# Typed pass of a graph network: the sum by nodes made from three bf16 parts, one turn later

**Trace summary.** One profiled execution on the slowest core, in us unless ns is written; L12 is line 12 of the kernel. 1 busy time (PEld: TensorE's weight loads), 2 busy tenths in 40 slices (PEclk: granted clock), 3 DMA queues, 4 the chain that ended last, 5 costly groups with the idle time before them and its releaser, 6 DMA issues. The chain is left out here.

```text
span 11377.3 us, 144952 instructions
## 1 busy us (share of the span) xinstructions
PE 6901.3 (61%) x52956; PEld 5305.9 (47%) x52956; DVE 6785.1 (60%) x8156; ACT 2828.3 (25%) x2654; POOL 6379.9 (56%) x6717
## 2 busy tenths in 40 slices
PE   9955555555555555699999998334443444344435
PEld 4433333333333333599989998333333333333334
DVE  5488888888888888422232223555555555555555
ACT  4333333333433333300000001112211211121112
POOL 4377777777777777100000000677777777777775
PEclk9967677677777767899999999666666666666667
DMA  9933333333333333599979997444444444444442
GB/s 385 396 119 131 132 128 128 128 128 128 128 131 133 129 128 127 185 371 370 370 276 370 369 370 260 119 106 106 111 106 106 107 110 106 106 108 109 106 106 71
DMA packets 480426, 2020.11 MB, mean 178 GB/s; under 512 B 193465, under 2 KB 246136, under 8 KB 354776
## 3 DMA queue, kind: packets, MB, share of 16 engines
q1 hardware_dynamic: 205304, 1283.59, 32.4%
q0 software_dynamic: 206272, 317.25, 11.7%
q10 hardware_dynamic: 68768, 418.23, 10.0%
HBM read 1385.92 MB, written 632.61 MB: 177 GB/s over the span
## 5 line engine op out<-in xcount | busy, mean ns | idle before, releaser
L1305 POOL DMA_INDIRECT big<-Pd,mt x3223 | 3041.2, 944 | 1170.8 <-issue 944.5
L433 POOL DMA_INDIRECT big<-Yd,ix x3223 | 3041.3, 944 | 1012.5 <-issue 981.9
L532 PE MATMUL ps<-ring 128*128 128x490 bf16 x3223 | 1409.5, 533 | 1774.5 <-DVE ring L470 1759.4
L467 DVE TENSOR_TENSOR ring<-ps,vw 128x2940 bf16<-128x2940 f32 (+1 forms) x516 | 1725.4, 3344 | 399.0 <-PE ps L534 399.0
L532 PEld LDWEIGHTS ps<-ring 128*128 128x128 bf16 x3223 | 408.9, 127 | 2565.9 <-DVE ring L470 1371.0
L1334 DVE TENSOR_TENSOR ps<-ps,big 128x1024 f32<-128x1024 f32 x403 | 481.9, 1226 | 1696.9 <-DMA big<-Pd,mt 1696.9
L1441 PE MATMUL ps<-idt,total 128*128 128x128 f32 x135 | 63.9, 474 | 2146.6 <-DVE total L1347 2146.6
L554 ACT ACTIVATE Z<-ps 128x1470 bf16<-128x1470 f32 (+1 forms) x584 | 797.0, 1399 | 1243.6 <-PE ps L534 1243.6
L554 ACT ACTIVATE big<-ps 128x1470 bf16<-128x1470 f32 (+1 forms) x576 | 785.0, 1398 | 1219.0 <-PE ps L534 1219.0
L671 PE MATMUL ps<-big,cb 128*128 128x192 bf16 x12642 | 1065.5, 246 | 0.0
L671 PEld LDWEIGHTS ps<-big,cb 128*128 128x128 bf16 x12642 | 1036.4, 98 | 11.5
(11 more groups left out here) (215 smaller groups left out, 11980.0 us busy)
## 6 DMA issues: line engine op xcount, KB each, us to landing
Yd<-big SPq DMA_DIRECT2D x196, 1024.0 KB, 8.8
Aj<-Z SPq DMA_DIRECT2D x65, 3062.5 KB, 9.9
big<-Aj SPq DMA_DIRECT2D x130, 1531.2 KB, 8.4
cb<-Aj ACTq DMA_DIRECT2D x130, 1531.2 KB, 8.4
Aj<-big SPq DMA_DIRECT2D x64, 3062.5 KB, 9.9
cb<-Aj SPq DMA_DIRECT2D x128, 1531.2 KB, 8.3
Z<-Aj ACTq DMA_DIRECT2D x128, 1531.2 KB, 8.6
dr<-in_dstr SPq DMA_DIRECT2D x135, 1152.0 KB, 7.3
```

The source lines that it names most:

```text
L433: e.indirect_dma_start(gv[j][:, k, 0:64], None, table, bass.IndirectOffsetOnAxis(ap=ix[j][:, k:k + 1], axis=0)).then_inc(sm[f"g{j}"], 16)
L467: nc.vector.tensor_tensor(one[r][:, 0:m, :], bc_t(iof, m, W * NT), bc_f(vw[j][:, k], m, W * NT), ALU.is_equal)
L532: nc.tensor.matmul(PS[q][:, 0:W * NT], olo[r][:, c, :], one[r][:, c, :], start=True, stop=False)
L1305: e.indirect_dma_start(gv[j][:, k, :], None, Pd, bass.IndirectOffsetOnAxis(ap=mt[j][:, k:k + 1], axis=0)).then_inc(sm[f"g{j}"], 16)
```

**Starting point.**

| | before |
|---|---|
| median of the timed runs | 11379.33 us |
| the profiled execution's own time | 11379.2 us |
| its span | 11377.3 us |
| PE, DVE, ACT, POOL busy, share of the span | 61%, 60%, 25%, 56% |
| granted TensorE clock, 2000 to 3000 us | 0.70 |
| busy in 2000 to 3000 us: PE, DVE, ACT, POOL | 549.00, 828.62, 393.03, 755.90 us |

**Task.**

```python
W = jnp.einsum('rb,bio->rio', comp, basis)          # 64 relations, 64x64 each
msg = node_feats[src] * norm
seg = etype.astype(jnp.int32) * N + dst
s = jax.ops.segment_sum(msg, seg, num_segments=R * N).reshape(R, N, -1)
h = jnp.einsum('rni,rio->no', s, W) + bias
...
x = _layernorm(x + _L0_gnn_ref(x, src, dst, edge_type_64, edge_weight1, ...))
```

**Change tried.** The gathered rows lie in `gv` with 64 columns. After the weighting, ACT copies them to bf16 (`high`), DVE subtracts this part (`rest`), ACT copies the remainder to bf16 (`middle`), and DVE subtracts again into bf16 (`low`). The three parts and their columns of ones and zeros lie in `parts`. The one-hot `oh` is bf16, and PE multiplies it as weights with 195 columns of parts in each chunk (`agg`). DVE adds the three sums (`add_parts`), PE transposes the total (`turned_sum`), and DVE adds it into `acc`. Parts and sum of a block are made in the turn after its weighting. POOL starts the gathers of a block once the low part of the block two before is made, and its 13th gather waits for the sum of the block before.

```diff
--- before.py
+++ after.py
@@ -365,9 +365,13 @@
 
             def loc(name, shape, dt=F32):
                 return s.enter_context(nc.sbuf_tensor(name, shape, dt))
-            gv = [big[:, KA * 65 * j:KA * 65 * (j + 1)].rearrange("p (k f) -> p k f", f=65) for j in range(2)]
-            o0, o1 = KA * 130, KA * 130 + KA * P
-            oh = big[:, o0:o1].rearrange("p (k n) -> p k n", n=P)
+            F, FP = 65, 196
+            gv = [big[:, KA * 64 * j:KA * 64 * (j + 1)].rearrange("p (k f) -> p k f", f=64) for j in range(2)]
+            o0, o1 = KA * P, KA * P + KA * P // 2
+            oh = big[:, o0:o1].bitcast(BF16).rearrange("p (k n) -> p k n", n=P)
+            parts = loc("parts", [P, KA * FP], BF16)[:, :].rearrange("p (k f) -> p k f", f=FP)
+            part = [parts[:, :, F * q:F * q + 64] for q in range(3)]
+            total = loc("summed", [P, F])
             aj = [Z[:, 0:HD].bitcast(BF16), big[:, o1:o1 + HD].bitcast(BF16)]
             aw = [a.rearrange("p (c k d) -> p c k d", c=NT, k=KA) for a in aj]
             ring = [loc(f"ring{j}", [P, RS], BF16) for j in range(2)]
@@ -383,8 +387,8 @@
             def copied(b, t):
                 return 3 * b + t // 3 + 1
 
-            ag = [PS[0][0:65, P * j:P * (j + 1)] for j in range(2)]
-            pw = [PS[0][:, 2 * P + KA * j:2 * P + KA * (j + 1)] for j in range(2)]
+            ag, turned = PS[0][:, 0:3 * F], PS[0][0:F, 2 * P:3 * P]
+            pw = [PS[0][:, 3 * P + KA * j:3 * P + KA * (j + 1)] for j in range(2)]
             iof = PS[1][:, 0:W * NT]
             trip = [PT_[:, 1024 + 1536 * q:2560 + 1536 * q].rearrange("p (s x) -> p s x", s=3)[:, :, 0:W * NT].rearrange(
                 "p s (d c) -> p c s d", c=NT) for q in range(2)]
@@ -421,17 +425,16 @@
             def gpsimd(e):
                 def turn(b, j, i):
                     if not at(b, 0):
-                        e.wait_ge(sm["pe"], reg(e, b))
+                        e.wait_ge(sm["lo"], reg(e, b))
                     e.wait_ge(sm["ix"], reg(e, b + 1))
                     e.sem_inc(sm["pool"], 1)
-                    first, last = at(b, 0), at(b, NA - 1)
-                    done = reg(e, 3 * b)
+                    first, last, b = at(b, 0), at(b, NA - 1), reg(e, b)
                     for k in range(LA if last else KA):
-                        if k == 19 and not first:
-                            e.wait_ge(sm["cm1"], done)
+                        if k == 12 and not first:
+                            e.wait_ge(sm["pe"], b)
                             e.sem_inc(sm["pool"], 1)
                         e.indirect_dma_start(
-                            gv[j][:, k, 0:64], None, table,
+                            gv[j][:, k, :], None, table,
                             bass.IndirectOffsetOnAxis(ap=ix[j][:, k:k + 1], axis=0)).then_inc(sm[f"g{j}"], 16)
                 short_blocks(e, turn, NA)
 
@@ -442,8 +445,9 @@
                                             ALU.add).then_inc(sm["io"], 1)
                 nc.vector.memset(oex[1][:, GM - 1, :], 0.0).then_inc(sm["io"], 1)
                 nc.vector.memset(olo[1][:, GM - 1, :], 0.0).then_inc(sm["io"], 1)
-                for j in range(2):
-                    nc.vector.memset(gv[j][:, :, 64:65], 1.0).then_inc(sm["io"], 1)
+                for q in range(3):
+                    nc.vector.memset(parts[:, :, F * q + 64:F * q + F], 0.0 if q else 1.0).then_inc(sm["io"], 1)
+                e.sem_inc(sm["lo"], 1)
 
                 def prep(b, j, loaded, n):
                     e.wait_ge(sm[f"m{j}"], loaded)
@@ -470,10 +474,26 @@
                     nc.vector.tensor_tensor(olo[r][:, 0:m, :], bc_t(iof[:, 0:P], m, P),
                                             bc_f(cl[j][:, KA:2 * KA][:, k], m, P), ALU.is_equal).then_inc(sm[f"gb{g}"], 1)
 
-                def add(b, j):
+                def add(b, n):
                     at = e.value_load(basea[0:1, bass.ds(b, 1)], min_val=0, max_val=N)
-                    dst = acc[0:65, bass.ds(at, P)]
-                    nc.vector.tensor_tensor(dst, dst, ag[j], ALU.add).then_inc(sm["acc"], 1)
+                    e.wait_ge(sm["tr"], n)
+                    dst = acc[0:F, bass.ds(at, P)]
+                    nc.vector.tensor_tensor(dst, dst, turned, ALU.add).then_inc(sm["acc"], 1)
+
+                def rest(j, n, kn):
+                    e.wait_ge(sm["hi"], n)
+                    nc.vector.tensor_tensor(gv[j][:, 0:kn, :], gv[j][:, 0:kn, :], part[0][:, 0:kn, :],
+                                            ALU.subtract).then_inc(sm["rs"], 1)
+
+                def low(j, n, kn):
+                    e.wait_ge(sm["mi"], n)
+                    nc.vector.tensor_tensor(part[2][:, 0:kn, :], gv[j][:, 0:kn, :], part[1][:, 0:kn, :],
+                                            ALU.subtract).then_inc(sm["lo"], 1)
+
+                def add_parts(n):
+                    e.wait_ge(sm["pe"], n)
+                    nc.vector.tensor_reduce(total[:, :], ag.rearrange("p (s f) -> p f s", s=3), AX.X,
+                                            ALU.add).then_inc(sm["sm"], 1)
 
                 def weight(j):
                     nc.vector.tensor_copy(pw[j], wgt_[j]).then_inc(sm["pw"], 1)
@@ -487,34 +507,48 @@
                     e.wait_ge(sm["vw"], n)
                     group(j, 0, n)
                     if not first:
+                        rest(1 - j, b, KA)
                         e.wait_ge(sm["mul"], b)
                     if not last:
                         prep(b + 1, 1 - j, 16 * (i + 1 + j), reg(e, b + 2))
+                    if not first:
+                        low(1 - j, b, KA)
                     e.wait_ge(sm["cm0"], c1)
                     group(j, 1, n)
-                    e.wait_ge(sm["pe"], n)
+                    if not first:
+                        add_parts(b)
                     nc.vector.tensor_tensor(oh[:, 0:kn, :], bc_t(iof[:, 0:P], kn, P), bc_f(rl[j][:, 0:kn], kn, P), ALU.is_equal)
                     e.wait_ge(sm["cm2"], c1)
                     group(j, 2, n)
+                    e.wait_ge(sm["cm1"], c2)
+                    group(j, 3, n)
                     if not first:
-                        add(b - 1, 1 - j)
+                        add(b - 1, b)
                     if not last:
                         weight(1 - j)
-                    e.wait_ge(sm["cm1"], c2)
-                    group(j, 3, n)
                     e.wait_ge(sm[f"g{j}"], 16 * KA * i + 16 * kn)
-                    nc.vector.tensor_tensor(gv[j][:, 0:kn, 0:64], gv[j][:, 0:kn, 0:64], bc_f(pw[j][:, 0:kn], kn, 64),
+                    nc.vector.tensor_tensor(gv[j][:, 0:kn, :], gv[j][:, 0:kn, :], bc_f(pw[j][:, 0:kn], kn, 64),
                                             ALU.mult).then_inc(sm["mul"], 1)
 
-                e.wait_ge(sm["io"], 8)
+                e.wait_ge(sm["io"], 9)
                 prep(0, 0, 16, 1)
                 weight(0)
                 short_blocks(e, turn, NA)
-                e.wait_ge(sm["pe"], NA + 1)
-                add(NA - 1, 0)
+                rest(0, NA, LA)
+                low(0, NA, LA)
+                add_parts(NA)
+                add(NA - 1, NA)
 
             def tensor(e):
-                e.sem_inc(sm["pe"], 1)
+                def agg(n, kn):
+                    e.wait_ge(sm["lo"], n)
+                    for k in range(kn):
+                        last = nc.tensor.matmul(ag, oh[:, k, :], parts[:, k, 0:3 * F], start=(k == 0), stop=(k == kn - 1))
+                    last.then_inc(sm["pe"], 1)
+
+                def turned_sum(n):
+                    e.wait_ge(sm["sm"], n)
+                    nc.tensor.transpose(turned, total[:, :], idt[:, :]).then_inc(sm["tr"], 1)
 
                 def turn(b, j, i):
                     first, last, b = at(b, 0), at(b, NA - 1), reg(e, b)
@@ -523,6 +557,10 @@
                         g, t = min(k // GC, GN - 1), k // 3
                         c = k - GC * g
                         r = g % 2
+                        if k == GC and not first:
+                            agg(n, KA)
+                        if k == 2 * GC and not first:
+                            turned_sum(b)
                         q = 2 + 3 * ((j + t) % 2) + k % 3
                         if c == 0:
                             e.wait_ge(sm[f"gb{g}"], n)
@@ -534,26 +572,36 @@
                         mm = nc.tensor.matmul(PS[q][:, 0:NT], olo[pr][:, pc, :], oex[pr][:, pc, :], start=False, stop=True)
                         if k % 3 == 2 or k == (LA if last else KA) - 1:
                             mm.then_inc(sm[f"cm{t % 3}"], 1)
-                    e.wait_ge(sm["mul"], n)
-                    kn = LA if last else KA
-                    for k in range(kn):
-                        mm = nc.tensor.matmul(ag[j], gv[j][:, k, :], oh[:, k, :], start=(k == 0), stop=(k == kn - 1))
-                    mm.then_inc(sm["pe"], 1)
                 short_blocks(e, turn, NA)
+                agg(NA + 1, LA)
+                turned_sum(NA)
 
```

(17 more changed lines are left out.)

**Predicted.** POOL's issue of 25 gathers, 31.25 us a turn, was taken to bound the typed pass; a new loop through the 13th gather gives 36.3 us, +5.05 us in some 127 turns, +640 us: 12020 us, from 11820 to 12130.

**Outcome.** The edit cost 7.1% of the run time.

| | before | after |
|---|---|---|
| median of the timed runs | 11381.14 us (8 runs) | 12184.59 us (8 runs) |
| ratio to before | | 1.0706, 95% interval 1.0695 to 1.0718 |
| span of the profiled execution | 11377.3 us | 12186.1 us |
| weighting (L506, now L530), first to last start | 598.1 to 4592.0 us | 601.0 to 5395.2 us |
| one turn, that stretch over 128 | 31.20 us | 37.45 us |

The kernel became 803 us slower. The turn of the typed pass grew by 6.25 us, and 128 of those are 800 us; the next long PE stage begins 801.6 us later, so nearly nothing moved outside the pass.

A forecast was written before the change was run, and what follows sets the result against it.

The forecast's parts named there:

- That POOL bounds the pass before the change: Typed pass before the change: POOL's issue of 25 gathers sets the turn at 31.25 us; DVE needs about 28.5 us.
- that the change is slower: Whole kernel: slower by 640 us, at 12020 us; chance 0.94.
- The loop, link by link: Typed pass: weighting, copies, parts, sum to 18.9 us, gather 13 at 19.2, gather 25 at 34.2, next weighting: 36.7 us.
- The new instructions: DVE and ACT, each turn: two subtractions near 1.82 us each, a reduction of 0.35 us, two ACT copies, 1.6 us.
- the 0.3 us put in between the end of the sum and the gather that waits for it: POOL's 13th gather: sum ends at 18.9 us, gather issues at 19.2 us after the weighting begins.
- the lowering of the loop for a faster clock: Typed pass: 36.7 us a turn at half clock taken as 36.3 us, the granted clock being 0.70.
- At full clock DVE bounds the turn at 34.9 us: DVE at full clock: 28.5 + 5.6 for group 1's later start + 0.8 for reduction, add and weight; loop about 34.
- The rival that the parts and the sum fit within the gathers' 31.25 us: Typed pass: sum ends before POOL's 13th wait, about 13.8 us; kernel stays at 11379 or 11370 us; within 0.2%, chance 0.03.

**Why the forecast of the direction held and its size was too small.**

**The cause.** The change is slower because it closes a loop round the whole turn. The 13th gather of a block may go only when the sum of the block before is made; the change makes that sum depend on a chain that begins with the weighting of that block (first group of one-hots, ACT's copies, middle part, low part, 25 matmuls, 18.9 us after the weighting begins), and behind the 13th gather stand twelve more at 1.25 us and the landing, before the next weighting can begin. That is 37.2 us, where POOL's bare issue of 25 gathers takes 31.2. The proof has two sides. With POOL's hold put back where it was, at the 20th gather, the changed kernel took 11853 us instead of 12185. And the kernel before, given only the new hold, took 11380 us against 11379: the wait is free as long as the sum comes early.

**What lies under the loop.** Cutting the loop gives back 332 of the 803 us. The other 471 us are a second limit that the change also brought: DVE's chain of 34.86 us a turn, which holds the two subtractions of 1.82 us and 3.5 us of waiting for ACT's middle part. That part, made behind two of ACT's copies, lies on both paths: made ahead of them, with the new hold, it brought the sum 3 us sooner and the kernel to 11758 us; with the old hold as well, the kernel took 11587 us.

**That POOL bounds the pass before the change, and that the change is slower:** right. The turn was 31.20 us, which is 25 gathers of 1.25.

**The loop, link by link:** right to 0.2 us up to the end of the sum. Forecast and measured, in us from the weighting: first group built 6.5 and 6.5; ACT's copies 11.2 and 11.3; middle part 12.9 and 12.7; low part 14.75 and 14.6; sum 18.9 and 18.9; from the 25th gather to the next weighting 2.46 and 2.52. The new instructions had the sizes put in: subtractions 1.82 and 1.83 us, ACT copies 1.54 and 1.56 (1.6 forecast), the reduction 0.35 (forecast 0.35, with no row beside it).

**The step that failed is the size of the loop: the 0.3 us put in between the end of the sum and the gather that waits for it, a pause of POOL put in at nothing, and the lowering of the loop for a faster clock.** Forecast were 36.3 us a turn and 640 us in all; measured are 37.45 us and 803. The missing 1.15 us a turn have three parts:

- 0.4 us: the loop was worked out as 36.7 us at half clock, and then lowered to 36.3 for turns that might run faster. The granted clock was 0.50 in the first group and 0.50 in the sum, in the turn looked at, and the sum's 25 matmuls took 3.5 to 4.3 us in every turn. With ACT's middle part made first they took 2.30 us in 32 of 128 turns, and in just those POOL did not wait, and the turn took 32.8 us against 34.0: that is what full clock in the sum gives back, and the changed kernel had no such turn. Over the pass the granted clock was 0.61 to 0.64, below the 0.70 to 0.71 of before. In the turns looked at, it was at 1.00 in the last two matmuls of the group of chunks ahead, before the change (3001.5 to 3002.0 us) and after it (3000.3 to 3000.8 us). Before, the f32 sum's 5.5 us of unbroken matmuls followed at 1.00, and the first group behind it ran at 1.00 too; after, PE idles 7 us ahead of the first group and 4.9 us ahead of the sum, and both run at 0.50. That the lost f32 matmuls are what lowered the clock is read from these two traces, and no run tried it alone. The Trainium skill, "TensorE: Matmul & The Clock Gate", section "HAM oscillation — how this bites in real kernels", describes a kernel whose PE waits between bursts of matmuls and starts every burst cold. This trace agrees for the two bursts on the path, with 0.50 in both; in the kernel before, a burst behind 4.18 us of idle time began at 1.00 and was at 0.50 some 0.6 us later.
- 0.5 us: from the end of the sum to the gather that waited for it the forecast allowed 0.3 us, the gap between two gathers in a row; measured are 0.79 us. That end is modelled by the profile, but a gather that waited for a DVE instruction, in the kernel with one operand in PSUM told of below, also began 0.87 us after the end of it.
- 0.4 us: an extra gap of POOL, 1.95 us instead of 0.30, in 32 of the 128 turns, at the gather behind the one that waited. Those turns took 38.64 us in the mean, the others 37.06. It was in no row of before.

With these, 36.3 + 0.4 + 0.5 + 0.4 is 37.6 us against 37.45 measured. The lowering by itself would not have spoiled the forecast: 36.7 us a turn gives about 12070 us, still under its upper bound of 12130. The restart and the pause, which it had left out, are another 115 us over 128 turns and carry the time over that bound.

**"At full clock DVE bounds the turn at 34.9 us":** the clock was at half there, yet the size fits: DVE had ended its work 35.1 us after the weighting began, and with the old hold, when the gathers no longer held it, the turn was 34.86 us. That is in part luck. The figure was meant for full clock and is met at half clock, and two errors in it nearly cancel: the second group began 6.1 us later than before (14.5 instead of 8.4 us after the weighting), not 5.6, and the rest added 0.6 us, not 0.8.

**The rival that the parts and the sum fit within the gathers' 31.25 us:** it asked that the sum end before POOL comes to the wait, put at about 13.8 us. The stretched gathers brought POOL there only at 15.4 us, but the sum ended at 18.9, and POOL waited for it in 128 turns of 128, 542 us in all.

**A cost that the forecast had not seen at all.** DVE's two subtractions, which take both operands from SBUF, hold up the gather that POOL begins beside them: in the changed kernel one gather a turn takes 1.64 us and one 2.31 us instead of 0.94. There the delay is hidden, because POOL then waits for the sum anyhow. Where that wait was gone (old hold and middle part first, 32.78 us a turn) it set the turn: with the second operand of each subtraction taken from PSUM, at the same length, the gathers took 0.94 us again and the kernel fell from 11587 to 11523 us. That kernel leaves out the right values of the middle and low parts, and its operand differs in type and pattern as well as in place. What then remains above 11379 us is DVE's chain of 32.27 us, longer than POOL's 31.20: over 128 turns 137 of the 144 us.

**What to carry to other kernels.**

A wait costs what lies between its release and its due time: find when the waiting engine would come to it (here 15.4 us into the turn) and when the signal can come (18.9), and if the signal depends on what the waiting engine feeds, add the loop up in full, with the restart (0.79 us here). Price the matmuls that replace a long unbroken run at the clock of short bursts: here they ran at 0.50 where the f32 run had 1.00. Before elementwise work is given to DVE beside POOL's gathers, see whether both its inputs lie in SBUF; the weighting with its weights in PSUM disturbed no gather, the same-sized subtraction from SBUF did (its bf16 operand may matter too; no run tells).

**What the runs showed of the hardware.**

A DVE subtraction of 128 x 1600 (f32 less bf16, both in SBUF) stretches a gather issued beside it: it ended 0.81 and 0.82 us after the subtraction in the changed kernel, 0.81 us twice in the kernel with the old hold and the middle part first, which is nearly the 0.94 us of a whole gather. With the second operand in PSUM, f32 and one value repeated 64 times, the gathers beside it took 0.94 us. The Trainium skill, "SBUF — State Buffer", section "Who interferes with whom", states that a DVE instruction with two SBUF inputs contends with a GpSimd instruction that reads SBUF; these runs agree, and they show it for the gathers, whose indices lie in SBUF, as far as the operand's place is what counts and not its type or pattern. The same section says that a `tensor_tensor` did not stall a DMA of the GpSimd queue; for these gathers the measurement says otherwise.

Once in four turns POOL paused 1.95 us at one gather (the timeline of POOL after):

```profile
1030.33 0.94 POOL L436 DMA_INDIRECT big<-Yd,ix  x1 [4.29 <-PE ps L546]
1033.22 0.94 POOL L436 DMA_INDIRECT big<-Yd,ix  x1 [1.95 <-issue]
1034.47 0.94 POOL L436 DMA_INDIRECT big<-Yd,ix  x1 [0.30 <-issue]
```

It came at 1033.22, 1183.32, 1333.30 and 1483.44 us and so on, 32 times in the pass, always at the gather behind the one that waited. With the middle part first it also came 32 times, each time in a turn in which POOL had waited for the sum and never in the 32 turns in which it had not. It was absent from the whole pass of the kernel before, also with the new hold, and of the kernel with the old hold and the middle part first, where POOL waited for nothing inside a block. In these runs it goes with a wait that holds in the middle of a block; no run tells what it is, and it stays open.
